# Walking back a time-warping path two rows per look-up, on eight cores of Trainium2

**Profiler page.** One profiled execution on the slowest core, in us unless ns is written; L12 is line 12 of the kernel. 1 busy time (PEld: TensorE's weight loads), 2 busy tenths in 40 slices (PEclk: granted clock), 3 DMA queues, 4 the chain that ended last, 5 costly groups with the idle time before them and its releaser, 6 DMA issues.

```text
span 151.9 us, 3071 instructions; the slowest of 8 cores (150.6 to 151.9 us)
## 1 busy us (share of the span) xinstructions
PE 128.1 (84%) x1095; PEld 93.4 (62%) x1095; DVE 99.2 (65%) x371; ACT 60.0 (39%) x142; POOL 39.2 (26%) x110
## 2 busy tenths in 40 slices
PE   6889899999866869999888798759777786999992
PEld 1449788999655647884544466522222253999991
DVE  0684699482665866669999989854444454785552
ACT  3235274554661725538656756550000002323220
POOL 6864987886536531000000000000000001000000
PEclk9999999999999999999999999987999999699999
DMA  6499930000000000210000000000000000000001
GB/s 95 118 312 289 283 121 6 0 0 4 0 0 0 2 0 4 51 37 2 0 0 4 0 0 4 2 4 0 0 0 0 0 0 0 6 0 0 0 4 35
DMA packets 2329, 5.26 MB, mean 35 GB/s; under 512 B 978, under 2 KB 1696, under 8 KB 2058
## 3 DMA queue, kind: packets, MB, share of 16 engines
q1 hardware_dynamic: 2168, 4.81, 10.8%
q10 hardware_dynamic: 146, 0.25, 1.3%
HBM read 4.72 MB, written 0.35 MB: 33 GB/s over the span
## 4 chain that ended last, share of the span: by engine, by line
issue 46%; PE 37%; DVE 9%; ACT 2%; DMA 2%; POOL 1%; POOLq 1%; DVEq 0%
PE PS L1065 32%; DMA X<-in_x_dram 2%; PE PS L1102 2%; DVE bst L707 1%; PE PS L1174 1%; POOL PICK L499 1%; ACT XNT L511 1%; DVE mv L710 1%; PE PS L1140 1%; DVE X L860 1%; DVE QN L776 1%; POOLq L128 1%; DVE PT L717 0%; DVE qss L775 0%; PE PS L1083 0%
## 5 line engine op out<-in xcount | busy, mean ns | idle before, releaser
L1065 PE MATMUL PS<-idle 128*128 128x512 bf16 (+2 forms) x121 | 43.3, 393 | 1.5 <-POOL idle L356 1.5
L480 POOL TENSOR_TENSOR rstd<-std,less_half 128x2 f32<-128x2 f32 x5 | 3.5, 705 | 76.6 <-DVE std L713 76.6
L1065 PEld LDWEIGHTS PS<-WT,EDGE 128*64 128x64 f32 x102 | 10.0, 135 | 13.9 <-DVE WT L943 12.7
L1065 PE MATMUL PS<-WT,EDGE 128*64 128x1 f32 x102 | 13.6, 203 | 4.1 <-DVE WT L943 3.9
L961 DVE SCALAR_TENSOR_TENSOR hit<-JH,PS,FT 128x16 f32<-128x16 f32 x39 | 9.4, 241 | 11.4 <-PE PS L1065 10.4
L1065 PEld LDWEIGHTS PS<-idle 128*128 128x128 bf16 (+1 forms) x121 | 12.7, 106 | 4.9 <-issue 2.4
L943 DVE TENSOR_TENSOR_SCAN WT<-MT,PS,PT 16x65 f32<-16x65 f32 x39 | 13.5, 345 | 1.4
L941 DVE TENSOR_TENSOR MT<-WT 16x64 f32<-16x64 f32 x53 | 11.1, 209 | 4.8 <-PE PS L1065 3.6
L1065 PEld LDWEIGHTS PS<-hs,blk 128*128 128x128 f16 x39 | 3.8, 97 | 16.7 <-DVE hit L961 16.7
L1065 PE MATMUL PS<-WT,ZW 128*64 128x128 f32 (+1 forms) x108 | 12.9, 288 | 0.0
L511 ACT ACTIVATE WT<-WT 16x128 f32<-16x128 f32 (+1 forms) x27 | 8.3, 308 | 10.0 <-DVE WT L943 9.7
(11 more groups left out here) (265 smaller groups left out, 305.3 us busy)
## 6 DMA issues: line engine op xcount, KB each, us to landing
MW<-in_moe_dram SPq DMA_DIRECT2D x1, 2048.0 KB, 12.1
MW<-in_moe_dram SPq DMA_DIRECT2D x1, 1028.0 KB, 15.1
wi<-in_ffn_dram SPq DMA_DIRECT2D x1, 576.0 KB, 4.6
AR<-in_rest_dram SPq DMA_DIRECT2D x1, 258.0 KB, 2.6
X<-in_x_dram SPq DMA_DIRECT2D x2, 128.0 KB, 3.8
AF<-in_first_dram ACTq DMA_DIRECT2D x1, 243.5 KB, 4.4
cost_rows<-PT SPq DMA_DIRECT2D x2, 64.0 KB
out_dram<-XO SPq DMA_DIRECT2D x1, 128.0 KB, 1.9
```

The source lines that it names most:

```text
L480: G.tensor_tensor(rstd[:, n, t0:t1], std[:, n, t0:t1], less_half[:, 0:t1 - t0], ALU.pow).then_inc(done, 1)
L1065: return nc.tensor.matmul(o, l, r, start=start, stop=stop, **kw)
```

**Timings so far.**

| what | us |
|---|---|
| median of 3 runs, all cores | 154.3 (153.31 to 154.33) |
| the profiled execution's own time | 153.57 |
| its span on the slowest core | 151.9 |
| the table's 53 steps | 57.1 to 96.3 |
| from the last step to the first look | 96.3 to 100.7 |
| the walk, 39 looks | 100.7 to 121.1 |
| TensorE busy, 84.0 to 90.0 | 5.14 |
| VectorE busy, 84.0 to 90.0 | 5.44 |
| ScalarE busy, 84.0 to 90.0 | 4.25 |
| two products of codes (COMB, 128x128 f16), from the first's start to the next group's | 0.06 |
| a product of zeros, 512 columns | 0.38 |

**Task.**

```python
def _align_one(small, large):            # small: ctx (77 rows), large: layernorm(x) (512 rows)
    D = _pairwise_euclidean(small, large)
    R = _dtw_cost(D)                     # R[i,j] = D[i,j] + min(up, left, diagonal)
    i_idx, j_idx, valid = _backtrack(R, T_small, T_large)
    contrib = small[i_idx] * valid[:, None]
    return jnp.zeros((T_large, d)).at[j_idx].add(contrib)

def step(carry, _):                      # of _backtrack, from the last corner to the first
    i, j, done = carry
    cd, cu, cl = R[i-1, j-1], R[i-1, j], R[i, j-1]      # BIG outside
    choice = jnp.argmin(jnp.stack([cd, cu, cl]))
    ni = jnp.where(choice <= 1, i - 1, i)
    nj = jnp.where((choice == 0) | (choice == 2), j - 1, j)
    ...
x = x + attention(layernorm(x), ctx, mask)
x = x + ffn(layernorm(x))
x = x + align(ctx, layernorm(x))
x = x + experts(layernorm(x))
```

**Patch.** FT gets a third set of NI columns, for two rows at once. `codes` adds four products with JOIN and two with BELOW to each pair of blocks, so that its lower row's codes carry on through the row above; the last two wait for the scan of the pair before. ScalarE copies the second half of the codes to UB (`below`), and `last_left` scans against that copy. The walk looks up rows 38, 37, 35, ... 1, that is 20 look-ups (LOOKS); each result is written to a second bank too (DUP), and from there the rows in between are found in three groups of 7, 6 and 6 (ODD), each by a comparison, a product and a sum; two groups stand inside the walk, the third behind it. The table's steps that have `codes` in them no longer have `keep`; some places of `codes`, `last_left` and `ways_T` in the order of the steps move by one to three. FT has four blocks of output in place of three. On GpSimd constants are made at other places.

```diff
+    NR = RW * NI + NI
+    FB_W = 512 // NR
+    NW = 2 * -(-NS // 2)
+    NC0 = 32 - NI
...
-    CODES = {12: 0, 15: 1, 17: 2, 20: 3} | {k: (k - 7) // 4 for k in range(23, NK, 4)}
+    CODES = {12: 0, 15: 1, 18: 2, 21: 3} | {k: (k - 8) // 4 for k in range(24, NK, 4)}
+    BELOWS = {7: 0, 8: 1, 10: 2, 11: 3} | {w: (w - 5) // 2 for w in range(13, NS, 2)}
     SIGNS = {5: 0, 6: 1, 7: 2} | {w: (w - 3) // 2 for w in range(9, NS, 2)}
-    LEFTS = {14: 0, 16: 1, 19: 2, 22: 3} | {k: (k - 9) // 4 for k in range(25, NK, 4)}
-    WAYS = {15: 0, 17: 1, 18: 2, 19: 3, 21: 4, 22: 5, 25: 6, 26: 7} | {k: (k - 11) // 2 for k in range(27, NK, 2)}
+    LEFTS = {14: 0, 17: 1, 20: 2, 23: 3} | {k: (k - 11) // 4 for k in range(27, NK, 4)}
+    WAYS = {15: 0, 16: 1, 18: 2, 19: 3, 21: 4, 22: 5, 24: 6, 25: 7} | {k: (k - 11) // 2 for k in range(27, NK, 2)}
+    ODD = ((12, NI - 1), (6, 12), (0, 6))
+    DUP = (2, 1, 0)
     LOW_POOL = 5
+    LOOKS = [RF - 1] + list(range(RF - 2, 0, -RW))
...
+            G.memset(FX[:, 0:1], 0.0)
+            step.link(G.memset(COMB[:, :], 0.0))
+            step.link(G.memset(JOIN[:, 0, :, :], 0.0))
+            step.link(G.tensor_scalar(JOIN[:, 1, :, :].rearrange("p r m -> p (r m)"), ones_f[:, :], ident[:, HB - 1:HB], -FAR, ALU.mult, ALU.mult))
+            step.link(G.memset(BELOW[:, :, :], 0.0))
+            halves = lambda t: t.rearrange("p (h m) -> p h m", h=2)
+            for s, f in ((0, -1.0), (1, FAR)):
+                r = slice(s * HB, (s + 1) * HB)
+                step.link(G.tensor_scalar(halves(COMB[r, :])[:, :, 0:NI], halves(ident[r, r])[:, :, 0:NI], f, None, ALU.mult))
+            for g in range(RW):
+                n = min(NC0, NI - g * NC0)
+                for s, a, f in ((0, 0, -0.5 * FAR), (1, 0, 0.5 * FAR), (1, 1, FAR)):
+                    r = slice(s * HB, (s + 1) * HB)
+                    step.link(G.tensor_scalar(halves(JOIN[r, a, g, :])[:, :, NI:NI + n], halves(ident[r, r])[:, :, g * NC0:g * NC0 + n], f,
+                                              None, ALU.mult))
+                step.link(G.tensor_copy(halves(BELOW[0:HB, g, :])[:, :, NI:NI + n], halves(ident[0:HB, 0:HB])[:, :, g * NC0:g * NC0 + n]))
...
+            def below(b):
+
+                act.wait_ge(v_ps2, b + 1)
+                copy(UB[:, :], PS[:, VB[b], 2 * CB:4 * CB]).then_inc(ub_ok, 1)
...
+                if w in BELOWS:
+                    below(BELOWS[w])
                 if w in SIGNS:
                     signs(SIGNS[w])
                 rows_up(w)
                 if w >= FB_W + OUT_LAG and (w - OUT_LAG) % FB_W == 0:
                     ways_out((w - OUT_LAG) // FB_W - 1)
+            below(len(PAIRS) - 3)
             signs(len(PAIRS) - 2)
             signs(len(PAIRS) - 1)
-            for n in range((NS - 1 - OUT_LAG) // FB_W, -(-NS // FB_W)):
+            below(len(PAIRS) - 2)
+            for n in range((NS - 1 - OUT_LAG) // FB_W, -(-NW // FB_W)):
+                if (n + 1) * FB_W >= NW:
+                    below(len(PAIRS) - 1)
...
             def last_left(b):
-                at, nw = PAIRS[b][0] * CB, PAIRS[b][1] * CB
-                dve.wait_ge(v_ps2, b + 1)
+                at, nw = PAIRS[b][0] * CB, 2 * CB
+                dve.wait_ge(ub_ok, b + 1)
                 if b:
                     dve.wait_ge(f_ok, b)
-                V.tensor_tensor_scan(FX[:, 1 + at:1 + at + nw], PS[:, VB[b], 0:nw], BS[:, 0, 0:nw],
+                V.tensor_tensor_scan(FX[:, 1 + at:1 + at + nw], PS[:, VB[b], 0:nw], UB[:, :],
                                      FX[:, at:at + 1] if b else 0.0, ALU.max, ALU.max).then_inc(f_ok, 1)
...
             def look(i, came, par):
-                V.scalar_tensor_tensor(hit[:, :, :], JH[:, :, :], came, bc(FT[:, i // RW:i // RW + NB, i % RW, i // RW].unsqueeze(2), [P, NB, 2]),
+                p = i // RW
+                f = FT[:, p + 2:p + 2 + NB, RW * NI + p] if i % RW else FT[:, p:p + NB, p]
+                V.scalar_tensor_tensor(hit[:, :, :], JH[:, :, :], came, bc(f.unsqueeze(2), [P, NB, 2]),
                                        ALU.is_equal, ALU.mult, accum_out=hs[:, par:par + 1]).then_inc(hit_ok, 1)
             with nc.allow_low_precision(reason="whole numbers below 2048, exact in float16"):
                 dve.wait_ge(came_ps, 1)
-                dve.wait_ge(fT_sb, -(-NS // FB_W))
-                for n in range(RF):
-                    i = RF - 1 - n
+                dve.wait_ge(fT_sb, -(-NW // FB_W))
+
+                def odd_came(g):
+
+                    a, b = ODD[g]
+                    full = [P, b - a, NB, 2]
+                    dve.wait_ge(dup_ps, min(NI - a, len(LOOKS) - 1))
+                    V.tensor_tensor(odd_eq[:, a:b, :, :], bc(JH[:, :, :].unsqueeze(1), full),
+                                    bc(PS[:, DUP[g], 2 * a + 2:2 * b + 2:2].unsqueeze(2).unsqueeze(3), full), ALU.is_equal).then_inc(eq_ok, 1)
+
+                def odd_found(g):
+
+                    a, b = ODD[g]
+                    t = FT[:, a:a + 1, NI + a]
+                    rows = bass.AP(t.tensor, t.offset, [list(t.ap[0]), [NR + 1, b - a], [NR, NB]])
+                    dve.wait_ge(eq_ok, g + 1)
+                    V.tensor_tensor(odd_eq[:, a:b, :, :], odd_eq[:, a:b, :, :], bc(rows.unsqueeze(3), [P, b - a, NB, 2]), ALU.mult).then_inc(found_ok, 1)
+
+                def odd_sums(g):
+
+                    a, b = ODD[g]
+                    dve.wait_ge(found_ok, g + 1)
+                    return V.tensor_reduce(odd_hs[:, a:b], odd_eq[:, a:b, :, :].rearrange("p i b t -> p i (b t)"), AX, ALU.add)
+
+                for n, i in enumerate(LOOKS):
                     if n:
                         dve.wait_ge(b_ps, n)
                     look(i, PS[:, 5, i + 1:i + 2], n % 2)
-            dve.wait_ge(b_ps, RF)
+                    for g, after in enumerate((8, 14)):
+                        if n == after:
+                            odd_came(g)
+                        if n == after + 1:
+                            odd_found(g)
+                        if n == after + 2:
+                            odd_sums(g)
+                odd_came(2)
+                odd_found(2)
+                odd_sums(2).then_inc(hit_ok, 1)
+            dve.wait_ge(b_ps, len(LOOKS) + 1)
...
+                signs_of = lambda b: SG[:, b % 2, :].rearrange("p (w r c) -> p r w c", w=2, r=RW)
+                blocks = lambda o: o.rearrange("p (w c) -> p w c", c=CB)
                 for r in range(RW):
-                    mm(PS[r * HB:(r + 1) * HB, VB[b], 0:nw], JL[:, b, :], JR[:, 0:nw], stop=False)
+                    o = PS[r * HB:(r + 1) * HB, VB[b], :]
+                    mm(o[:, 0:2 * CB], JL[:, b, :], JR[:, :], stop=False, skip_group_check=True)
+                    if b == 0:
+                        mm(o[:, 2 * CB:4 * CB], idle[:, 0:HB], idle[:, 0:2 * CB], start=False, skip_group_check=True)
                 for r in range(RW):
-                    s = SG[:, b % 2, :].rearrange("p (w r c) -> p r w c", w=2, r=RW)[:, r, 0:n, :]
-                    ins = mm(PS[r * HB:(r + 1) * HB, VB[b], 0:nw].rearrange("p (w c) -> p w c", c=CB), COMB[:, :], s, start=False)
+                    o = PS[r * HB:(r + 1) * HB, VB[b], :]
+                    ins = mm(blocks(o[:, 0:nw]), COMB[:, :], signs_of(b)[:, r, 0:n, :], start=False, skip_group_check=True)
+                if b:
+                    at = 1 + PAIRS[b - 1][0] * CB
+                    t = FX[:, at:at + 1]
+                    shifted = bass.AP(t.tensor, t.offset, [list(t.ap[0]), [-1, 2], [1, 2 * CB]])
+                    for r in range(RW):
+                        o = PS[r * HB:(r + 1) * HB, VB[b], :]
+                        for a in range(2):
+                            mm(blocks(o[:, 2 * a * CB:2 * (a + 1) * CB]), JOIN[:, a, r, :], signs_of(b - 1)[:, 1, :, :], start=False,
+                               skip_group_check=True)
+                    pe.wait_ge(f_ok, b)
+                    for r in range(RW):
+                        o = PS[r * HB:(r + 1) * HB, VB[b], :]
+                        ins = mm(o[:, 0:4 * CB].rearrange("p (a n) -> p a n", a=2), BELOW[:, r, :], shifted, start=False, skip_group_check=True)
                 ins.then_inc(v_ps2, 1)
...
-                if k >= FED - 4:
+                if k >= FED - 4 and k not in CODES:
                     keep(EB[k % 2])
             steps_between(NS - 1)
             last = len(PAIRS) - 1
-            for w in range(max(WAYS.values()) + 1, 2 * last - 4):
+            for w in range(max(WAYS.values()) + 1, 2 * last - 2):
                 ways_T(w)
             codes(last - 1)
             codes(last)
             pe.wait_ge(ci_ok, 1)
             pe.wait_ge(c_walk, 1)
             mm(PS[:, 5, RF:RF + 1], sgn[:, :], cif[:, :]).then_inc(came_ps, 1)
-            for w in range(2 * last - 4, NS):
+            for w in range(2 * last - 2, NW):
                 ways_T(w)
-            for n in range(RF):
-                i = RF - 1 - n
+            for n, i in enumerate(LOOKS):
```

(74 more changed lines are left out.)

**Outcome.** Run time went down by 1.4%.

The changed kernel took 151.66 us (median of 4 runs, 151.57 to 151.89) against 153.94 us for the kernel before beside it (median of 4 runs, 153.31 to 154.33): a ratio of 0.986, with a 95% interval of 0.982 to 0.990. It is 2.3 us faster, where 5.9 us were forecast, and above the range's end of 151.2 us.

The account below looks back on a forecast made before the run. The prediction took chains of waits, not an engine's load, to set the end: 10.0 - 0.5 - 1.0 - 1.3 - 1.3 = 5.9 us saved, from 154.3 to 148.4 us, range 146.4 to 151.2 us.

Parts of the forecast that it names:

- The walk: In the row look-ups: 20 looks for 39 remove 19 periods of 0.524 us, 10.0 us saved before what is given back.
- the groups between looks: Inside the look-ups: six operations of the first two groups, each a little longer than its gap, cost 0.5 us in all.
- the last group: Behind the last look: comparison, product and sum at about 0.3 us each, and one more product, cost 1.0 us.
- From the table to the first look: Last two pairs become dependent: longer last scan, signs' 0.84 us ahead, two copies of some 0.3 us; 1.3 us more.
- The table: In the steps before the look-ups: late ScalarE copies and crowded steps cost 1.3 us in all; TensorE's sum hardly changes.
- two early scans: In the early steps: ScalarE's copy comes about 0.35 us late for each of two scans.
- each crowded step after step 40: From step 40 on, codes, differences and meeting sums share a step, which can delay the next edges by 0.1 to 0.2 us.
- The strongest way to the other side: Joined codes hold TensorE's queue: edges 0.63 us late in 13 pairs, 8.2 us, giving 155.3 us; slower had chance 0.02.

**Why the prediction was wrong.**

**The main cause.** A single wait of the change, in front of ScalarE's signs, stopped the table twice; it is a line that the excerpt of the change above leaves out. The signs had two buffers, and the codes now read the signs of the pair before as well; so the signs of a pair wait until the codes of the pair before are done. For pairs 2 and 3 those codes come late: ScalarE idled 1.74 us ahead of the first of them, and VectorE 1.00 and 1.24 us behind. With a third buffer of signs, the wait back at its old count and nothing else changed the kernel took 147.58 us for 151.66 us; the nine steps around the stops went from 9.2 us back to 6.9 us (6.3 us before the change). The time is then 0.8 us below the forecast of 148.4 us. The wait does this only together with other parts of the change: put alone into the kernel before, it cost 0.4 us of table.

**The walk: right in kind, and the gain a little larger.** The forecast was 10.0 us less for 19 looks of 0.524 us, 0.5 us back for the groups between looks and 1.0 us for the last group, 8.5 us net. The walk went from 20.5 to 11.3 us, 9.2 us less. The groups between looks cost nothing: an operation of 0.27 us there left the looks 0.52 us apart. The last group cost 0.76 us. With 39 looks of one row on the new table the walk was 20.5 us again.

**From the table to the first look: the size was off.** 1.3 us were forecast, 1.9 us measured (4.9 to 6.8 us where the clock held). 0.4 us of that was the same wait, in front of the last signs: with three buffers of signs the stretch took 6.4 us. The rest, 1.5 us, is the chain of codes, ScalarE's copy, scan and codes again that the forecast named.

**The table: the step that failed.** The forecast gave the table 1.3 us more: ScalarE's copy late by 0.35 us for two early scans, and 0.1 to 0.2 us for each crowded step after step 40. The first late scan came as said (0.34 us idle), and steps 22 to 52 lost 0.3 us, less than said. But it read ScalarE's order of work only for the length of its operations and passed over the changed wait in the signs, and it took the clock as given. Measured, the table lost 3.2 us on the core whose clock held: 2.3 us by the wait, 0.4 us by the first late copy, 0.3 us in steps 22 to 52, and 0.2 us more around the stops. The Trainium skill, "PSUM — Partial Sum Buffer", section "Engine vs sequencer instructions", calls the queues of ScalarE, VectorE and GpSimd strict FIFO. The trace agrees: everything that stood behind the signs waited, though the rows to copy were ready: with the third buffer they were copied at 70.35 us, in place of 72.15 us.

**The clock: left out of the sum.** On seven of eight cores TensorE's granted clock fell from 1.00 to 0.50 (2.4 to 1.2 GHz) behind the first or second stop. Core 1 had TensorE busy for 2.34 and 1.75 us of two stretches of 3 us, then 0.50 from 75 to 78; the table took 42.8 us for 41.8 us on the core that kept 1.00, so the fall costs 1.0 us. The products of zeros that the change removed from the steps with codes counted only together with the stops, as far as the medians show it: put back, the stops stayed, six of eight cores kept their clock and the time was 150.26 us (149.74 to 151.64) for 151.66 us; put back with three buffers they changed 147.58 to 147.41 us; taken out of the kernel before, 153.85 to 153.39 us, with one core of eight at 0.56 from 78 to 81 us. The Trainium skill, "TensorE: Matmul & The Clock Gate", section "What's actually happening", says that a gate passes half or all of the clock's pulses by how busy the engine has lately been. The rows agree as to the levels, 0.50 and 1.00, and with three buffers of signs no core fell between 69 and 84 us. But core 3 had TensorE busy for 2.33 and 1.76 us of the same two stretches as core 1 and kept 1.00, so the busy time of these stretches does not tell which core falls; that stays open.

**The sum for the slowest core.** Walk 9.2 us less; table 5.4 us more (3.2 us, 1.0 us by the clock behind the stops, 1.3 us by a lower clock in the first eight steps, each rounded); 2.0 us more up to the first look; 0.2 us less elsewhere: 2.0 us, from 151.9 to 149.9 us of span. The medians give 2.3 us.

**The strongest way to the other side** was that the joined codes would hold TensorE's queue and bring the edges a step of 0.63 us late in each of 13 pairs. TensorE was held, but by ScalarE's copies of rows, and at two pairs: for 1.01 and 0.63 us.

**What to carry to other kernels.**

When a step starts to read what the step before it produced, count the buffers of that product: the reader's new claim turns into a wait of the producer, and in an in-order queue everything behind that wait is late too. A diff that changes a number in one wait deserves the same sum as one that adds instructions. Short idle times of TensorE can have a second price, the clock: here 1.0 us of table. Products of zeros that nothing reads were worth what the stalls around them made of them: 1.4 us of the median with the stops, and nothing that the runs tell without.

**What the runs showed that I had not expected.**

- The same wait put into the kernel before cost 0.4 us in the table, not 2.3 us. ScalarE idled 1.39 us there too; what made the wait dearer in the changed kernel, the new copy in that queue or the later codes, was not tried.
- One program's eight cores fell at different times behind the same two stalls: core 6 at 73, core 1 at 74, core 0 at 75, core 5 at 78 us, core 3 not at all. Apart from core 0, which lost time at the start too, the table took between 41.8 and 42.8 us by that alone, where before it was 38.6 to 38.7 us on every core.
- Some cores lost 1.3 to 1.4 us in the table's first eight steps, with a mean granted clock of 0.72 from 57 to 63 us: one core of the changed kernel, one with three buffers, two with the zero products back, two with both. No core did in the profiled executions of the kernel before, of its two variants, or of the new table with 39 looks. The metric is the slowest core, so one such core counts in full. Its cause was not tried.
- The rest behind the walk took 29.8 to 29.9 us on cores 3 and 5 of the changed kernel, whose clock was 1.00 from 116 to 125 us, and 30.6 us on the others, all with 0.81.
